# Bias products of the key and value weights: chunks weighted and summed on VectorE, one column sum per block on TensorE

### What is the reference?

```python
xn = _layernorm(x, axis=-1)
# inside the attention:
mu = jnp.mean(X, axis=-1, keepdims=True)
var = jnp.mean(jnp.square(X - mu), axis=-1, keepdims=True)
Xn = (X - mu) * jax.lax.rsqrt(var + EPS) * ln_g + ln_b
Q = split_heads(Xn @ Wq + bq)
K = split_heads(Xn @ Wk + bk)
V = split_heads(Xn @ Wv + bv)
scores = jnp.einsum('bhqd,bhkd->bhqk', Q, K) / jnp.sqrt(jnp.float32(D_HEAD))
...
return AV @ Wo + bo
# after it:
g = _silu(_L0_ffn_ref(xn, L0_ffn_w_fc, L0_ffn_w_proj))
x = x + s * g
```

### Which lines change?

The bias of the keys and of the values was computed by 16 one-column f32 products each, in two turns of eight: for every 128 columns, four chunks of weight rows times the chunk of `ln_b`. Now VectorE multiplies each of the four chunks (128 x 512) by its column of `ln_b` and adds them up in `spread_rows`, which lies in `v32`, and TensorE multiplies the sum by a column of ones: four one-column products in one turn. The query bias stays as it was. The value turn moves from behind item 5 to behind item 6.

```diff
@@ -153,11 +153,11 @@
         if i == 1:
             turns.append(("g", K))
         if i == 2:
-            turns += [("b", K, 0), ("b", K, 1)]
+            turns.append(("b", K, 0))
         if i == 4:
             turns.append(("g", V))
-        if i == 5:
-            turns += [("b", V, 0), ("b", V, 1)]
+        if i == 6:
+            turns.append(("b", V, 0))
         if 4 <= i < 8:
             turns.append(group_units(0)[i])
         if i >= 8:
@@ -231,6 +231,7 @@
         qk32 = sb("qk32", [P, RING, G], F32)
         qk_head, qk_tail = sb("qk_head", [P, RING, G], F16), sb("qk_tail", [P, RING, G], F16)
         v32 = sb("v32", [P, JT, D], F32)
+        spread_rows = {K: v32[:, 0], V: v32[:, 1]}
         mx, mm, m_rows = kept["mx"], kept["mm"], kept["m_rows"]
         tps = ctx.enter_context(nc.psum_tensor("tps", [P, RING, 512], F32))
         pjs = ctx.enter_context(nc.psum_tensor("pjs", [P, RING, 512], F32))
@@ -247,6 +248,7 @@
         s_wh, s_wt = sem("s_wh"), sem("s_wt")
         s_asum, s_small, s_tern = sem("s_asum"), sem("s_small"), sem("s_tern")
         s_vb, s_vbw = sem("s_vb"), sem("s_vbw")
+        s_spread = sem("s_spread")
         s_stat, s_mean = sem("s_stat"), sem("s_mean")
         s_var1, s_r1, s_var1r, s_var2, s_vare, s_r2 = (sem(n) for n in ("s_var1", "s_r1", "s_var1r", "s_var2", "s_vare", "s_r2"))
         s_xn, s_xn2 = sem("s_xn"), sem("s_xn2")
@@ -308,7 +310,7 @@
                             load_quad_keys(sp, qk_dram, 0, slice(2 * G, S), kb[:, 0, :, 2 * G:S], ld_rest)
                         if (g, i) == (0, 6):
                             sp.wait_ge(s_wt, 3 * KT)
-                            sp.wait_ge(s_tp, AT["b", V, 1] + 1)
+                            sp.wait_ge(s_spread, 2 * KT)
                             sp.dma_start(fc[:], w_fc.rearrange("(k p) n -> p k n", p=P)).then_inc(ld_fc, 16)
                         sp.wait_ge(s_pt, QK_PER * g + i + 1)
                         for part, src in enumerate((qk_head, qk_tail)):
@@ -451,12 +453,14 @@
                                 act.wait_ge(s_pt, n + 1 - RING)
                             m, mt = divmod(i, KT)
                             if g == 0 and mt == 0:
-                                act.wait_ge(s_tr, OTHER["b", m, 1] + 1)
+                                act.wait_ge(s_tr, OTHER["b", m, 1 if m == Q else 0] + 1)
                             nc.scalar.activation(qk32[:, i % RING], pjs[:, i % RING], ACT.Identity, scale=kept["unscale"][:, m:m + 1],
                                                  bias=qk_bias[:, m, mt:mt + 1]).then_inc(s_pa, 1)
                         else:
                             if g:
                                 act.wait_ge(st_v[i - QK_PER], 16 * g)
+                            elif i == QK_PER:
+                                act.wait_ge(s_tp, AT["b", V, 0] + 1)
                             nc.scalar.activation(v32[:, i - QK_PER], pjs[:, i % RING], ACT.Copy, scale=V_SHIFT).then_inc(s_pa, 1)
                         if (g, i) == (0, 1):
                             weight_head(K, gained[:, 1], w_head[:, K])
@@ -506,6 +510,17 @@
                     dve.wait_ge(s_amax, m + 1)
                     nc.vector.tensor_copy(peak[:], amax[:, m:m + 1].to_broadcast([P, P])).then_inc(s_peak, 1)
 
+                def weigh_rows(m):
+
+                    dve.wait_ge(ld_w[m], 16)
+                    for k in range(KT):
+                        if k == 0:
+                            nc.vector.tensor_scalar(spread_rows[m], raw[:, m, k], vecs[:, 1, k:k + 1], None, ALU.mult).then_inc(s_spread, 1)
+                        else:
+                            dve.wait_ge(s_spread, KT * (m - K) + k)
+                            nc.vector.scalar_tensor_tensor(spread_rows[m], raw[:, m, k], vecs[:, 1, k:k + 1], spread_rows[m],
+                                                           ALU.mult, ALU.add).then_inc(s_spread, 1)
+
                 def scales(m):
 
                     e, c = AT["g", m], slice(m, m + 1)
@@ -529,10 +544,10 @@
                                                        ALU.mult, ALU.subtract).then_inc(s_wt, 1)
 
                 def bias(m, half):
-                    e, c = AT["b", m, half], slice(2 * half, 2 * half + 2)
+                    e, c = AT["b", m, half], slice(2 * half, 2 * half + 2) if m == Q else slice(0, KT)
                     dve.wait_ge(s_tp, e + 1)
                     to = qk_bias[:, m, c] if m < V else vb[:, c]
-                    nc.vector.tensor_tensor(to, tps[:, e % RING, 0:2], vecs[:, 2 + m, c], ALU.add).then_inc(s_tr, 1)
+                    nc.vector.tensor_tensor(to, tps[:, e % RING, 0:2 if m == Q else KT], vecs[:, 2 + m, c], ALU.add).then_inc(s_tr, 1)
 
                 def split_rows(k):
                     e = AT["m", k]
@@ -606,6 +621,7 @@
                 weight_tail(Q, gained[:, 0], w_head[:, Q], w_tail[:, Q])
                 dve.wait_ge(s_gain, 2 * KT)
                 whole_maximum(K, gained[:, 1])
+                weigh_rows(K)
                 for g in range(GROUPS):
                     if g > 0 and g + 1 < GROUPS:
                         statistics(g + 1)
@@ -626,6 +642,7 @@
                             scales(V)
                         if (g, i) == (0, 3):
                             statistics(1)
+                            weigh_rows(V)
                         if (g, i) == (0, 6):
                             weight_tail(V, gained[:, 0], w_head[:, V], w_tail[:, V])
                         if (g, i) == (1, 2):
@@ -656,7 +673,7 @@
                         if (g, i) == (0, 7):
                             normalise(1)
                         if (g, i) == (1, 0):
-                            dve.wait_ge(s_tr, OTHER["b", V, 1] + 1)
+                            dve.wait_ge(s_tr, OTHER["b", V, 0] + 1)
                             nc.vector.tensor_copy(vb_wide[:], vb[:].rearrange("p (k a) -> p k a", a=1).to_broadcast([P, KT, P])).then_inc(s_vbw, 1)
                         if (g, i) in ((1, 9), (3, 4)):
                             above(g // 2)
@@ -696,6 +713,14 @@
                         for k in range(KT):
                             last = nc.tensor.matmul(bank[:, mt:mt + 1], raw[:, m, k, (2 * half + mt) * P:(2 * half + mt + 1) * P], vecs[:, 1, k:k + 1],
                                                     start=(k == 0), stop=(k == KT - 1))
+                    last.then_inc(s_tp, 1)
+
+                def bias_of_sums(m):
+
+                    pe.wait_ge(s_spread, KT * (m - K + 1))
+                    bank = turn(("b", m, 0))
+                    for mt in range(KT):
+                        last = nc.tensor.matmul(bank[:, mt:mt + 1], spread_rows[m][:, mt * P:(mt + 1) * P], ones[:, 0:1], start=True, stop=True)
                     last.then_inc(s_tp, 1)
 
                 def whole_maximum(m):
@@ -768,7 +793,7 @@
                             if what[0] == "x":
                                 transpose_unit(what)
                             if what[0] == "b":
-                                bias(what[1], what[2])
+                                bias(what[1], what[2]) if what[1] == Q else bias_of_sums(what[1])
                             if what[0] == "g":
                                 whole_maximum(what[1])
                             if what[0] == "m":
```

### What does the profiler show before the change?

The page is one execution under the profiler, slowest core; times in us unless marked ns, Lnnn a source line. Parts: engine busy times, 40 slices in busy tenths (PEclk is TensorE's granted clock), DMA queues, the critical chain, the costliest instruction groups (busy, mean ns, idle before and its releaser), DMA issues.

```text
span 1654.7 us, 28807 instructions
## 1 busy us (share of the span) xinstructions
PE 1590.4 (96%) x10801; PEld 736.2 (44%) x10801; DVE 1118.1 (68%) x2457; ACT 939.3 (57%) x1941; POOL 1135.0 (69%) x587
## 2 busy tenths in 40 slices
PE   6899998989999999999999999999999999998987
PEld 4545554534444443544444444444444434343433
DVE  6574545559877877877687777767776777675016
ACT  4355342326575776667576766656675656564641
POOL 2223334106994999499689949895989599797962
PEclk9999999989999999999999999999999999999999
DMA  5454453451013101310311032124213312212135
GB/s 200 159 167 174 140 178 106 123 166 28 33 30 103 36 30 39 78 42 27 105 37 37 19 98 93 62 68 113 80 43 93 104 64 68 82 35 65 52 115 191
DMA packets 118594, 143.96 MB, mean 87 GB/s; under 512 B 8612, under 2 KB 84408, under 8 KB 118456
## 3 DMA queue, kind: packets, MB, share of 16 engines
q1 hardware_dynamic: 118456, 142.12, 27.7%
HBM read 84.16 MB, written 57.67 MB: 86 GB/s over the span
## 4 chain that ended last, share of the span: by engine, by line
PE 57%; POOL 16%; DVE 2%; issue 2%; DMA 1%; ACT 0%; SPq 0%; POOLq 0%; ACTq 0%; DVEq 0%
POOL acc L1339 14%; PE o_ps L1145 12%; PE mx_ps L107 12%; PE st_ps L1109 11%; PE ff_ps L1210 7%; PE ff_ps L1194 6%; PE mx_ps L1163 4%; PE mx_ps L1179 3%; PE st_ps L1112 2%; PE mx_ps L1159 1%; DVE mx L117 1%; POOL s_tl L1345 1%; POOL o L1350 1%; DMA gt<-gate 1%; POOL y L1359 0%
## 5 line engine op out<-in xcount | busy, mean ns | idle before, releaser
L1271 ACT ACTIVATE w<-st_ps 128x512 f32<-128x512 f32 (+1 forms) x1152 | 596.0, 571 | 376.5 <-PE st_ps L1109 205.7
L1339 POOL TENSOR_TENSOR acc<-acc,w 128x2048 f32<-128x2048 f32 x152 | 688.9, 4532 | 6.2
L117 DVE TENSOR_REDUCE mx<-mx_ps 128x1 f32<-128x512 f32 x752 | 502.6, 685 | 132.3 <-PE mx_ps L107 124.3
L107 PE MATMUL mx_ps<-kb,qc 96*128 96x512 f16 (+2 forms) x1232 | 423.0, 353 | 6.2 <-PEq L258 5.2
L1109 PE MATMUL st_ps<-qc,kb 98*128 98x512 f16 (+3 forms) x1280 | 355.8, 351 | 15.6 <-ACT w L1271 15.4
L1145 PE MATMUL o_ps<-w,vq 128*32 128x512 f32 (+3 forms) x2560 | 294.1, 541 | 0.0
L115 DVE CUSTOM_DVE_ANT_0 mx_ps<-mx_ps,mask_qk 128x128 f32<-128x128 f32 x480 | 235.7, 495 | 56.6 <-PE mx_ps L107 53.9
L1345 POOL TENSOR_TENSOR s_tl<-q,s_hd 128x256 f16<-128x256 f32 x160 | 107.1, 673 | 166.2 <-ACT s_hd L1300 166.1
L107 PEld LDWEIGHTS mx_ps<-kb,qc 96*128 96x128 f16 x1232 | 117.7, 97 | 216.3 <-DVE mx L117 68.3
L1109 PEld LDWEIGHTS st_ps<-qc,kb 98*128 98x128 f16 x1280 | 118.5, 99 | 169.3 <-ACT w L1271 99.5
L1194 PE MATMUL ff_ps<-xf,fc_T 128*128 128x256 f16 x1280 | 189.7, 273 | 0.0
(11 more groups left out here) (145 smaller groups left out, 1830.0 us busy)
## 6 DMA issues: line engine op xcount, KB each, us to landing
xin<-in_L_attn_X SPq DMA_DIRECT2D x8, 1024.0 KB, 7.0
qk_split<-qk_head SPq DMA_DIRECT2D x64, 128.0 KB
qk_split<-qk_tail SPq DMA_DIRECT2D x64, 128.0 KB
v_split<-v SPq DMA_DIRECT2D x32, 256.0 KB, 4.1
qc<-qk_split SPq DMA_DIRECT2D x32, 256.0 KB, 3.9
vq<-v_split SPq DMA_DIRECT2D x16, 512.0 KB, 5.0
xf<-xf_split SPq DMA_DIRECT2D x16, 512.0 KB, 3.8
gate<-g SPq DMA_DIRECT2D x32, 256.0 KB, 2.1
```

The costliest lines, as they stand in the source:

```text
L107: return nc.tensor.matmul(bank[:, 0:w], q[0:96, h, i * P:(i + 1) * P], k[0:96, h, 0:w], start=True, stop=True)
L117: return nc.vector.tensor_reduce(mx[:, k % 2, c, JT * h + i:JT * h + i + 1], bank[:, 0:w], AX.X, ALU.max)
L1271: nc.scalar.activation(w32[:, n % W_RING, h, 0:cols], st_ps[:, (HQ * n + h) % 3, 0:cols], ACT.Exp, scale=SCALE).then_inc(s_exp, 1)
L1339: nc.gpsimd.tensor_tensor(acc[:], first[:], w32[:, n % W_RING], ALU.add).then_inc(s_add, 1)
```

### How long did it take before?

| what | before |
|---|---|
| time, median of 3 runs | 1658.87 us (1657.68 to 1658.91) |
| the profiled execution: time | 1656.52 us |
| its span | 1654.7 us |
| granted TensorE clock, mean | 0.986 |
| TensorE busy | 1590.4 us (96%) |
| VectorE busy | 1118.1 us (68%) |
| ScalarE busy | 939.3 us (57%) |
| GpSimd busy | 1135.0 us (69%) |

### Did it help?

New time over old: 0.9965, so close to no change.

| | before | change |
|---|---|---|
| time, median of 8 runs each | 1658.28 us (1650.71 to 1659.37) | 1651.39 us (1649.88 to 1655.28) |
| ratio | 1 | 0.9965, 95% interval 0.9951 to 0.9979 |
| profiled execution: time, span | 1656.52, 1654.7 us | 1650.32, 1648.4 us |
| granted clock, mean | 0.986 | 0.990 |

The change makes the kernel 0.35% faster, 5.8 us by the ratio. Measured twice more, its ratio was 0.9978 (0.9964 to 0.9991) and 0.9965 (0.9952 to 0.9978). The predicted ratio of 0.9979 lies at the weak edge of the first interval, and the median of 1651.39 us is 1.4 us under the range.

A forecast was written before the change was run, and what follows sets the result against it. TensorE's nearly gapless queue was taken to bound the first 65 us. Some 5.5 us gained by the value maximum, a good half of TensorE's saving lost to VectorE's value block: 1658.9 - 3.5 = 1655.4 us, range 1652.8 to 1658.6.

The forecast's parts named there:

- a quarter of the products takes a quarter of the time: TensorE's key and value bias blocks: 4.04 and 3.63 us fall to about 1 us each, freeing 3.0 and 2.7 us.
- the half clock behind the key block would go: TensorE products after the first block: no slow stretch behind a 1 us block, giving back about 2.9 us more.
- the forecast's own terms: TensorE up to the value maximum: shorter first block, 3.0 us, plus slow stretch gone, 2.9 us; written as some 5.5 us early.
- VectorE's value block would eat a good half of the saving: VectorE ahead of the value scale: about 2.7 us added, delaying value head and tail, eating a good half of TensorE's saving.
- The tail's start: VectorE's value tail, started at 59.03 us before: expected at about 55.4 us with the clock kept, 56.4 without.
- the rows' lead: Next group's first normalised rows, awaited by TensorE until 64.43 us before: expected 2.6 to 3.8 us earlier.
- nothing behind would change the lead: Everything after the next group's first rows: nothing should take the gain back, so 3.5 us stays to the end.
- The sum: Whole kernel: 1658.9 - 3.5 = 1655.4 us.
- the way to be slower: Clock falls at the wait for weighted value rows or value tail: 3 to 4 us more, about 1661 us; slower 0.08.

### Why the prediction missed, and where the time came from

The forecast was 1655.4 us (1652.8 to 1658.6), that is 3.5 us faster; measured were 1651.39 us and a ratio of 0.9965, 5.8 us by the ratio. Two later measurements gave 0.9978 (3.6 us, nearly the forecast) and 0.9965.

**The main cause of the gain is the shorter key block on TensorE.** Its sixteen one-column products became four, so that it held the queue for 0.81 us instead of 3.90, and products behind it ran at full clock instead of half. TensorE came to the value maximum (the transpose that finds the largest value weight) 5.7 us earlier in the first pair of traces. With the key bias alone in the new way the ratio was 0.998 (0.997 to 0.999); with the value bias alone it was 1.0013 (1.0002 to 1.0024). The first rows of the next group reached TensorE 4.2 us earlier, counted from the query weights' tail on VectorE (38.2 us in three traces, 42.4 in two of the kernel before); with the key bias alone in the new way it was 2.9 us. The value bias in the new way adds the other 1.3 us only together with the key part. By itself it gained nothing there (42.41 us).

**That a quarter of the products takes a quarter of the time: right.** 4.04 us became 0.95 and 3.63 became 1.05 (forecast about 1 each).

**That the half clock behind the key block would go: right.** From 36 to 47 us the granted clock was 0.69 before and 1.00 after, and TensorE went from the end of the block to the value maximum in 5.3 us instead of 8.1, 2.8 us less (forecast 2.9). With the shorter block that makes 5.9 us by the forecast's own terms, of which it wrote 5.5; 5.7 were measured. The low clock is tied to the sixteen narrow f32 products: with them put back it was 0.69 again, and with twelve f16 products of 512 columns in their place 1.00. Whether the one column or the f32 does it was not separated. The rows then came 1.5 us later than in the change, against 4.3 us with the narrow block back.

**That VectorE's value block would eat a good half of the saving: wrong in size.** The change puts a chain of 3.5 us (forecast 2.7) on VectorE in front of the value scale, and I put the half of TensorE's saving that is lost down to it. Half was lost: some 8.3 us were freed (5.7 at the value maximum, 2.6 in the value block), and the rows came 3.8 us earlier, counted as above, in the first pair. But with these operations left out the rows came only 1.3 us earlier than with them, since VectorE then waited 1.74 us for GpSimd, as it does in the kernel before, and TensorE still waited 1.41 us for the value tail and 1.71 for rows. The tail's start (54.94 us, forecast 55.4) and the rows' lead (3.8 us, forecast 2.6 to 3.8) came out close all the same.

**That nothing behind would change the lead: wrong, twice, and this is the step that failed.** The sum took the lead at the first rows, 3.5 us, as the gain of the kernel. The lead there was about that (4.2 us), but it did not go through to the end unchanged.
- First, part of it was lost at once to half clock. From 57 to 71 us the granted clock was 0.63, 0.76 and 0.63 in three traces of the change, 1.00 and 0.88 in two of before, and the lead of 4.2 us at the first rows was 2.5 us (2.1 to 3.4) at the second value item. I had named this loss as the way to be slower, and left it out of the sum. New in front of it is TensorE's wait of 1.63 us for the value tail. That this wait alone brings the fall is not shown: the two waits for rows behind it (1.93 and 1.56 us) were there before (1.50 and 2.02), and half clock followed them in one of the two traces before and, at 0.76, with the key bias alone in the new way, where TensorE does not wait for the tail. The Trainium skill, "TensorE: Matmul & The Clock Gate", section "HAM oscillation — how this bites in real kernels", ties the fall to gaps of TensorE between bursts of work. The traces agree in part: 3.5 us of gaps within 5 us were followed by half clock in all traces of the change, and by full clock in one trace of the kernel before.
- Second, the lead then grew again, far behind the changed code: from 2.5 us between 70 and 115 us to 5.0 between 307 and 352 us. A microsecond of shift there was worth about two at the end. Eight products (1.73 us) added behind the changed code cost 4.3 us against the change on the same chip, sixteen (3.45 us) cost 7.3, and twelve wide products in front of the key sums, a delay of 1.5 us, cost the whole gain. Of the three only the sixteen are clear of plain delay by the times alone. The traces have all three late already at 307 us, by 3.7, 6.7 and 5.1 us. In those traces the granted clock is 0.89 from 270 to 300 us and 0.80 from 340 to 375 us, in three of the change 1.00 and 0.85. The mean clock of 25 executions of the change was 0.988 and of 78 of the kernel before 0.986.

So 2.5 us of lead at 70 us became 3.6 to 5.8 us at the end. What stays open is why a shift of one or two microseconds decides on the clock 200 us later. It is not fixed by the kernel alone: one of two traces of the kernel before also ran at 1.00 from 270 to 300 us.

### What carries over to other kernels?

Count a block of one-column f32 products on TensorE as its own time and as a possible stretch of half clock behind it: the key block became 3.1 us shorter, and TensorE stood 5.7 us earlier a few items on. Where the engine that takes over the work has a wait for a third engine, part of the work goes into that wait: here 3.5 us of it cost 1.3. Where the clock falls in many places, a gain or loss of a few microseconds may reach the end doubled, so add known work behind the change and see what it costs before trusting a sum.

### What was not expected of the hardware?

- TensorE's clock fell while its record was without a gap: 11.00 of 11.00 us busy from 36 to 47 us at a granted clock of 0.69. It fell behind five of six blocks of 32 recorded one-column f32 products. The sixth, the value block in the first trace before, was followed by 1.03 us for four products.
- The same three chained multiply-adds of 128 x 512 in f32 took 2.33 us for the keys and 2.99 us for the values. GpSimd had nothing to do beside the first; beside the second it worked on the power and two head copies, and those copies took 1.63 us instead of the 1.20 us they took with the block left out. That the two engines slowed each other fits this, but was not tested by itself: in the kernel before, beside other work of VectorE, the two copies took 1.82 us.
- Adding 3.45 us of full-clock products cost 6.6 to 7.3 us.
- Two traces of the kernel before stood 2.4 us apart from 70 to 273 us, counted from the query weights' tail, and 0.2 us apart from 307 to 352 us: the one that was late had its low clock behind the value block and the rows, at 53 to 70 us, the other at 284 us.
